# Attention scores as three float32r products of split q and k, with a new order of the groups between the steps

### What is the reference?

```python
# layer 0
xn = group_norm(x2, gn_w, gn_b)                       # 32 groups
qkv = einsum('oc,bct->bot', qkv_w, xn) + qkv_b        # 8 heads of q, k, v
weight = softmax(einsum('bct,bcs->bts', q * scale, k * scale))
a = einsum('bts,bcs->bct', weight, v)
x = (x2 + einsum('oc,bct->bot', proj_w, a) + proj_b) / sqrt(2)
# layer 1
qkv = x @ w_qkv + b_qkv
attn = softmax(q @ k.T * d_k ** -0.5)
return (attn @ v) @ w_proj + b_proj + x
```

### What was edited?

q and k are each kept as a float32r high part and a low part (the exact value minus the high part). ScalarE reads a q or k group out of PSUM twice, GpSimd subtracts. The scores are high x high + high x low + low x high, in float32r. The schedule places both proj parts in even steps, first and last, with the q, k and v groups between them, and leaves pv alone in odd steps; some groups and weight loads move by a step or two. q is held for one pair of heads at a time.

```diff
+QKV = ((0, ("v", 0, 1)), (0, ("v", 0, 2)), (1, ("v", 0, 3)), (2, ("k", 1, 0)), (3, ("k", 1, 1)), (3, ("q", 1, 0)), (4, ("v", 1, 0)), (6, ("v", 1, 1)), (6, ("q", 1, 1)),
+       (8, ("k", 2, 0)), (10, ("k", 2, 1)), (12, ("q", 2, 0)), (14, ("v", 1, 2)), (16, ("q", 2, 1)), (18, ("v", 1, 3)), (18, ("k", 3, 0)),
+       (20, ("k", 3, 1)), (20, ("q", 3, 0)), (22, ("q", 3, 1)))
 def schedule(layer):
-            step = 8 * p + 2 * quarter + 5
-            for part in range(2):
-                if step + 2 + part < STEPS - 1:
-                    items[step + 2 + part].append(("proj", p, quarter, part))
...
+    at = {(p, quarter): 8 * p + 2 * quarter for p in range(PAIRS) for quarter in range(4)}
+    for (p, quarter), scored in at.items():
+        if scored + 8 < STEPS - 1:
+            items[scored + 8].append(("proj", p, quarter, 0))
+    for step, item in QKV:
+        items[step].append(item)
+    for (p, quarter), scored in at.items():
+        if scored + 8 < STEPS - 1:
+            items[scored + 8].append(("proj", p, quarter, 1))
+        if scored + 5 < STEPS - 1:
+            items[scored + 5].append(("pv", p, quarter))
...
-        qs = sb("q_heads", [P, 2, T])
-        ks = sb("k_heads", [P, 2, T])
+        qs = sb("q_heads", [P, 2, T], F32R)
+        ks = sb("k_heads", [P, 2, 2, T], F32R)
+        qk_sum = sb("qk_sum", [P, 2, HALF])
...
+        def head_part(key, part):
+            kind, pair, half = key
+            return (qs[:, part] if kind == "q" else ks[:, part, pair % 2])[:, halves[half]]
...
 def scores(layer, step):
-                    for key in (("k", p, 0), ("k", p, 1), ("q", p, 0)):
-                        emptied(layer, key)
+                    pe.wait_ge(qk_split, 1 + max(place[layer, key] for key in (("k", p, 0), ("k", p, 1), ("q", p, 0))))
...
                 for half in range(2):
-                    for h in range(2):
-                        rows = slice(h * D, (h + 1) * D)
-                        last = nc.tensor.matmul(ps_s[(first + h) % SLOTS][:, halves[half]], qs[rows, p % 2, qb * P:(qb + 1) * P], ks[rows, p % 2, halves[half]],
-                                                start=True, stop=True)
+                    for n, (ql, kl) in enumerate(((HI, HI), (HI, LO), (LO, HI))):
+                        for h in range(2):
+                            rows = slice(h * D, (h + 1) * D)
+                            last = nc.tensor.matmul(ps_s[(first + h) % SLOTS][:, halves[half]], qs[rows, ql, qb * P:(qb + 1) * P], ks[rows, kl, p % 2, halves[half]],
+                                                    start=n == 0, stop=n == 2)
...
 def keep_qk(layer, key):
-                nc.scalar.activation((qs if kind == "q" else ks)[:, pair % 2, halves[half]], ps_m[n][:], ACT.Identity, bias=bias_at(layer, pair, "qk".index(kind)),
-                                     scale=SCALE if kind == "q" else 1.0).then_inc(small_free[n], 1)
+                nc.scalar.activation(head_part(key, HI), ps_m[n][:], ACT.Identity, bias=bias_at(layer, pair, "qk".index(kind)),
+                                     scale=SCALE if kind == "q" else 1.0)
+                if at > 1:
+                    act.wait_ge(qk_split, at - 1)
+                own(nc.scalar.activation(qk_sum[:, at % 2, :], ps_m[n][:], ACT.Identity, bias=bias_at(layer, pair, "qk".index(kind)),
+                                         scale=SCALE if kind == "q" else 1.0))
+                act.sem_inc(small_free[n], 1)
+                act.sem_inc(qk_out, 1)
...
 VectorE, each step
                     maxima(layer, 2 * step)
                     if step:
                         inverse(layer, 2 * step - 1)
                         turn(layer, 2 * step - 2)
-                    if not behind_q:
-                        for key in projections:
-                            add_projection(layer, key)
+                    for key in projections[:1]:
+                        add_projection(layer, key)
                     maxima(layer, 2 * step + 1)
                     inverse(layer, 2 * step)
-                    if behind_q:
-                        for key in projections:
-                            add_projection(layer, key)
+                    for key in projections[1:]:
+                        add_projection(layer, key)
...
 GpSimd
+            def rest_qk(layer, key):
+                pool.wait_ge(qk_out, 1).then_inc(qk_out, -1)
+                nc.gpsimd.tensor_tensor(head_part(key, LO), qk_sum[:, place[layer, key] % 2, :], head_part(key, HI).bitcast(F32), ALU.subtract).then_inc(qk_split, 1)
...
                     scale_probs(layer, 2 * step)
                     scale_probs(layer, 2 * step + 1)
+                    for key in before:
+                        if key[0] in "qk":
+                            rest_qk(layer, key)
```

More of the change, by code:

```diff
@@ L31 @@
 SHUFFLED = QUARTERS - BY_PE
+QKV = ((0, ("v", 0, 1)), (0, ("v", 0, 2)), (1, ("v", 0, 3)), (2, ("k", 1, 0)), (3, ("k", 1, 1)), (3, ("q", 1, 0)), (4, ("v", 1, 0)), (6, ("v", 1, 1)), (6, ("q", 1, 1)),
+       (8, ("k", 2, 0)), (10, ("k", 2, 1)), (12, ("q", 2, 0)), (14, ("v", 1, 2)), (16, ("q", 2, 1)), (18, ("v", 1, 3)), (18, ("k", 3, 0)),
+       (20, ("k", 3, 1)), (20, ("q", 3, 0)), (22, ("q", 3, 1)))
 def schedule(layer):
     items = [[] for _ in range(STEPS)]
-    for p in range(PAIRS):
-        for quarter in range(4):
-            step = 8 * p + 2 * quarter + 5
-            for part in range(2):
-                if step + 2 + part < STEPS - 1:
-                    items[step + 2 + part].append(("proj", p, quarter, part))
-    for step, item in ((0, ("v", 0, 1)), (1, ("v", 0, 2)), (1, ("v", 0, 3)), (2, ("k", 1, 0)),
[3 rows of a table removed]
[L48 to L53, removed]
+    at = {(p, quarter): 8 * p + 2 * quarter for p in range(PAIRS) for quarter in range(4)}
[9 more added lines that the diff above has]
+            items[scored + 5].append(("pv", p, quarter))
     return items
@@ L65 @@
 END_C = [("proj", 3, 3, 0), ("proj", 3, 3, 1), ("proj", 3, 2, 0), ("proj", 3, 2, 1)]
-WEIGHTS = [("k", 1, 0), ("q", 1, 1), ("v", 2, 3), ("v", 3, 4), ("o", 0, 5), ("k", 2, 6), ("q", 2, 8), ("o", 1, 11),
-           ("k", 3, 13), ("o", 2, 18), ("q", 3, 19), ("v", 4, 20), ("v", 5, 21), ("k", 4, 24), ("q", 4, 25), ("o", 3, 27)]
+WEIGHTS = [("k", 1, 0), ("q", 1, 1), ("v", 2, 2), ("v", 3, 3), ("o", 0, 5), ("k", 2, 6), ("q", 2, 8), ("o", 1, 11),
+           ("k", 3, 13), ("o", 2, 18), ("q", 3, 19), ("v", 4, 20), ("v", 5, 22), ("k", 4, 24), ("q", 4, 25), ("o", 3, 27)]
 def group_banks():
@@ L82, in group_banks, with qk_places @@
     return {key: n % 2 for n, key in enumerate(found for found in order if found[1][0] != "turn")}
+def qk_places():
+    order = []
+    for layer in range(LAYERS):
+        order += [(layer, key) for key in (FIRST_K, FIRST_Q, SECOND_K, SECOND_Q)]
+        order += [(layer, key) for step in schedule(layer) for key in step if key[0] in "qk"]
+    return {key: n for n, key in enumerate(order)}
 def build(nc, x, w, pm, y):
@@ L157, in build @@
         o_split = sem("o_split")
+        qk_out = sem("qk_out")
+        qk_split = sem("qk_split")
         act_own = sem("act_own")
@@ L182, in build @@
         bank = group_banks()
+        place = qk_places()
         steps = [schedule(layer) for layer in range(LAYERS)]
@@ L283, in _ @@
         def _(pe):
-            holder = {}
             def start_small(layer, key):
@@ L289, in start_small @@
                 pe.wait_ge(small_free[n], 1).then_inc(small_free[n], -1)
-                holder[n] = (layer, key)
                 return ps_m[n]
-            def emptied(layer, key):
-                if holder[bank[layer, key]] == (layer, key):
-                    pe.wait_ge(small_free[bank[layer, key]], 1)
             def project_qk(layer, key):
@@ L337, in scores @@
                 if qb == 0:
-                    for key in (("k", p, 0), ("k", p, 1), ("q", p, 0)):
-                        emptied(layer, key)
+                    pe.wait_ge(qk_split, 1 + max(place[layer, key] for key in (("k", p, 0), ("k", p, 1), ("q", p, 0))))
                 if qb == NC8 // 2:
-                    emptied(layer, ("q", p, 1))
+                    pe.wait_ge(qk_split, 1 + place[layer, ("q", p, 1)])
                 first = 2 * (layer * STEPS + step)
@@ L346, in scores @@
                 for half in range(2):
-                    for h in range(2):
-                        rows = slice(h * D, (h + 1) * D)
-                        last = nc.tensor.matmul(ps_s[(first + h) % SLOTS][:, halves[half]], qs[rows, p % 2, qb * P:(qb + 1) * P], ks[rows, p % 2, halves[half]],
-                                                start=True, stop=True)
-                        if half == 1:
-                            last.then_inc(scores_ready, 1)
+                    for n, (ql, kl) in enumerate(((HI, HI), (HI, LO), (LO, HI))):
[3 more added lines that the diff above has]
+                                                    start=n == 0, stop=n == 2)
```

(14 more changed lines are left out.)

### What does the profiler show before the change?

One profiled execution on the slowest core, in us unless ns is written; L12 is line 12 of the kernel. 1 busy time (PEld: TensorE's weight loads), 2 busy tenths in 40 slices (PEclk: granted clock), 3 DMA queues, 4 the chain that ended last, 5 costly groups with the idle time before them and its releaser, 6 DMA issues. The chain is left out here.

```text
span 484.0 us, 8495 instructions; the slowest of 8 cores (478.2 to 484.0 us)
## 1 busy us (share of the span) xinstructions
PE 449.7 (93%) x2756; PEld 293.8 (61%) x2756; DVE 368.4 (76%) x502; ACT 252.5 (52%) x437; POOL 214.4 (44%) x205
## 2 busy tenths in 40 slices
PE   0499999999999999889999999999999999988995
PEld 0377666666665665445877766666666666644584
DVE  3647776888888878888664777688888878888842
ACT  1626565555556545544642756555554655444464
POOL 1034455545545544643441545554554554345421
PEclk9999999999999999988999999999999999999899
DMA  8301789987898888889500078788888785787762
GB/s 197 109 0 20 153 166 194 219 200 166 179 206 190 189 172 203 175 197 206 132 1 2 22 179 196 177 205 197 188 199 182 172 196 129 163 187 164 177 177 101
DMA packets 30715, 76.08 MB, mean 157 GB/s; under 512 B 8656, under 2 KB 9680, under 8 KB 30672
## 3 DMA queue, kind: packets, MB, share of 16 engines
q1 hardware_dynamic: 26928, 68.73, 61.0%
q10 hardware_dynamic: 3744, 6.82, 8.1%
HBM read 10.51 MB, written 2.10 MB: 26 GB/s over the span
## 5 line engine op out<-in xcount | busy, mean ns | idle before, releaser
L773 POOL TENSOR_SCALAR probs<-probs,row_inv 128x1024 f32<-128x1024 f32 x120 | 134.8, 1123 | 201.5 <-POOLq L772 104.5
L576 DVE TENSOR_REDUCE neg_max<-ps_scores 128x1 f32<-128x1024 f32 x128 | 155.1, 1213 | 79.1 <-DVEq L575 78.5
L459 ACT ACTIVATE probs<-ps_scores,neg_max 128x1024 f32<-128x1024 f32 x120 | 134.2, 1118 | 132.4 <-ACTq L455 131.5
L592 DVE STREAM_TRANSPOSE probs_blocks<-probs 128x1024 f32<-128x1024 f32 x120 | 147.0, 1225 | 0.0
L349 PE MATMUL ps_scores<-k_heads,q_heads 64*128 64x512 f32 x512 | 132.0, 635 | 8.3 <-ACT probs L459 7.4
L380 PE MATMUL ps_small<-probs_t,v_pixels 128*64 128x256 f32 x1024 | 117.3, 382 | 0.8 <-PEq L289 0.8
L380 PEld LDWEIGHTS ps_small<-probs_t,v_pixels 128*64 128x64 f32 x1024 | 72.7, 137 | 36.1 <-issue 1.6
L349 PEld LDWEIGHTS ps_scores<-k_heads,q_heads 64*128 64x128 f32 x512 | 44.9, 189 | 58.8 <-issue 45.4
L395 PEld LDWEIGHTS ps_small<-o_hi,w_o 128*128 128x128 f32 x256 | 44.7, 193 | 37.8 <-issue 37.6
L395 PE MATMUL ps_small<-o_hi,w_o 128*128 128x256 f32 x256 | 62.3, 308 | 1.1 <-PEq L289 1.1
L317 PE MATMUL ps_small<-xs,w_k 128*128 128x512 f32 x192 | 49.1, 406 | 4.3 <-DVE xs L676 3.5
(11 more groups left out here) (63 smaller groups left out, 225.6 us busy)
## 6 DMA issues: line engine op xcount, KB each, us to landing
probs_t<-probs_blocks SPq DMA_DIRECT2D x480, 128.0 KB, 2.7
w_stage<-w ACTq DMA_DIRECT2D x26, 256.0 KB, 5.0
acc<-x SPq DMA_DIRECT2D x8, 256.0 KB, 6.2
probs_t<-w SPq DMA_DIRECT2D x4, 256.0 KB, 10.1
y<-acc SPq DMA_DIRECT2D x4, 256.0 KB, 2.1
y<-acc SPq DMA_DIRECT2D x8, 128.0 KB, 1.9
w_stage<-w SPq DMA_DIRECT2D x2, 256.0 KB, 10.1
per_partition<-pm SPq DMA_DIRECT2D x1, 20.0 KB, 7.1
```

Source lines behind the costliest of these rows:

```text
L459: nc.scalar.activation(probs_of(layer, u), ps_s[n % SLOTS][:], ACT.Exp, bias=neg_max[:, u % 2:u % 2 + 1], accum_out=row_sum[:, u % 2:u % 2 ...
L576: nc.vector.tensor_reduce(neg_max[:, u % 2:u % 2 + 1], ps_s[(2 * layer * STEPS + u) % SLOTS][:], AX_X, ALU.max, negate=True).then_inc(max_ ...
L592: done = nc.vector.transpose(blocks[g % 3][:, :, :, u % 2, u // 2 % 2, :].rearrange("p t c i -> p c t i"), probs_of(layer, u).rearrange("p ...
L773: nc.gpsimd.tensor_scalar(probs_of(layer, u), probs_of(layer, u), row_inv[:, u % 8:u % 8 + 1], 1.0, ALU.mult, ALU.mult).then_inc(probs_rea ...
```

### What were the times without the change?

| | before |
|---|---|
| median of 3 timed runs | 485.45 us (483.8 to 486.11) |
| profiled execution, span of the slowest core (core 4) | 484.0 us (other cores 478.2 to 481.9) |
| its mean granted TensorE clock | 0.983 |
| PE (TensorE matmul) busy | 449.7 us, 93% |
| DVE (VectorE) busy | 368.4 us, 76% |
| ACT (ScalarE) busy | 252.5 us, 52% |
| POOL (GpSimd) busy | 214.4 us, 44% |
| DMA, mean rate | 157 GB/s |

### What was predicted before the run?

TensorE was taken to bound the middle of both layers. From 485.5 us, 21 saved in scores, 4 added for layer starts and 3 for uneven VectorE adds gave 471 us, 8 in 10 between 459 and 482.

### Did it help?

The edit saved 2.6% of the run time.

| | before | changed |
|---|---|---|
| median | 485.45 us | 472.83 us |
| ratio, 95% interval | | 0.9741 [0.9709, 0.9772] |
| profiled span, slowest core | 484.0 us | 472.3 us (core 3) |
| PE busy | 449.7 us | 426.6 us |
| DVE busy | 368.4 us | 367.9 us |

A forecast was written before the change was run, and what follows sets the result against it.

The forecast's parts named there:

- strongest other side: Scores on TensorE: the two heads' float32r products do not pair, 1.0 us more a step, about 535 us; slower 0.10.
- The size of the saving: Scores on TensorE: 1.99 us a step falls to about 1.5, 0.45 us less, 21 us in all.
- the 46 steps: Both layers: the 46 or so steps where TensorE binds, each to save 0.45 us, 21 us together.
- The last eight steps gain little: End of each layer: the last eight steps hold few groups and gain little; no size given.
- the bound of some 5.3 us: VectorE has some 5.3 us of work in a 6.2 us step; a shorter TensorE step returns about 1.0 us at most.
- The layer starts, 2 us each: Start of each layer: GpSimd's subtractions stand before the first scores, about 2 us each, 4 in all.
- Uneven steps for VectorE, 3 us: Even steps carry both output parts: VectorE has 1.3 us of adds in one step, none in the next; 3 us charged.
- The 7 us of costs in the sum: Added to the time: 4 us for the two layer starts and 3 us for VectorE's uneven adds.

### Why the prediction of 471 us held, and which steps of it missed

**The cause of the gain.** The float32r scores carry most of the 12.6 us: they became shorter on TensorE, which binds the first 24 of the 32 steps of both layers (busy 63.29 of 64 us in the middle of layer 0). A step's scores, twelve float32r products of 64 rows, take 1.58 us where the float32 products took 1.91, and only because the two heads run side by side: with the heads kept apart by a wait they took 3.13 us and the kernel 549.8 us. With the two parts of the output projection put back to their old steps and the float32r scores kept, the kernel took 473.9 us beside 474.39 for the full change on the same chip: the place of proj adds nothing measurable to the gain. The new order with float32 scores gave 0.7% (478.75 us beside 482.25, medians of four cores). The products with the whole old order of the groups did not fit into SBUF, so their share apart from the new places of q, k and v was not measured.

**Whether the heads pair: right in kind, its price too low.** The prediction named as its strongest other side that the heads would not run side by side, 1.0 us a step more than before and about 535 us. They do run side by side; kept apart, a step's scores took 1.22 us more than before, and the kernel 549.8 us. The Trainium skill, "TensorE: Matmul & The Clock Gate", Part 3, says that products on distinct row groups of the array run concurrently; the 1.58 against 3.13 us agree.

**The size of the saving: missed.** The prediction took 1.99 us for a step's scores before and about 1.5 after, 0.45 saved. The 1.99 is the length of a record that reaches past the start of the next work; from start to start it was 1.91, and the new scores take 1.58. The saving is 0.33 us, so over the 46 steps that the prediction counted 15 us and not 21.

**"The last eight steps gain little": missed.** Steps 24 to 31 gained 4.4 and 5.8 us, the largest of all stages; between cores at full clock it was 4.3 us in each layer. With proj's old places and all else of the change these steps took 38.0 and 37.7 us at full clock, so some 2.7 to 3.1 us came with a q group that moved ahead of them (2.9 us of TensorE work) and the shorter scores, and 1.6 and 1.2 us with proj's new place. The rest is TensorE's clock. With proj's old places it stood idle 1.8 to 2.3 us at a time for exponentials, and on seven of eight cores its granted clock fell to half in the steps of layer 0, which cost 1.4 to 3 us; in the changed kernel seven of eight cores kept full clock, with idle times of at most 0.94 us. In the changed kernel VectorE binds there, as these stretches show:

```profile
core 3: us, PE busy (x) PEld busy (x) DVE busy (x) ACT busy (x) POOL busy (x), PEclk, DMA share, GB/s
...
184.00:219.00 35.00, 29.58 (x236) 20.57 (x234) 34.64 (x46) 19.53 (x37) 21.64 (x20) 1.00 0.96 212
```

VectorE is busy 34.64 of 35 us, TensorE 29.58. Seven steps take 36.44 us, 5.2 a step; the bound of some 5.3 us that the prediction read for VectorE was right.

**The layer starts, 2 us each: right for the first, wrong for the second.** GpSimd's subtractions were expected to delay the first scores of each layer. The first maximum came 2.3 us later in layer 0. With the first pair's subtractions on VectorE instead of GpSimd, 1.7 us of it went away. At layer 1 the scores waited only 0.36 us for GpSimd. The 2.2 us lost between the layers go with the new order instead: with proj's old places the stretch was 37.80 us, near the 37.44 of before, and with the new order and float32 scores it was 40.86. That the sum held there was luck. The order's end of layer 0, core 0 of the changed kernel:

```profile
219.22 0.35 PE L404 MATMUL ps_small<-o_hi,w_o 128*128 128x256 f32 x1 [0.67 <-PEq L304]
...
219.78 1.23 DVE L593 TENSOR_REDUCE neg_max<-ps_scores 128x1 f32<-128x1024 f32 x1
...
221.05 3.67 PE L389 MATMUL ps_small<-probs_t,v_pixels 128*64 128x256 f32 x32 [0.89 <-PEq L304]
...
224.65 1.09 PE L374 MATMUL ps_scores<-ident,probs_blocks 128*128 128x128 f32 x8
```

and of the kernel before:

```profile
226.17 3.67 PE L380 MATMUL ps_small<-probs_t,v_pixels 128*64 128x256 f32 x32 [0.80 <-issue]
226.40 1.22 DVE L576 TENSOR_REDUCE neg_max<-ps_scores 128x1 f32<-128x1024 f32 x1
...
229.77 1.09 PE L365 MATMUL ps_scores<-ident,probs_blocks 128*128 128x128 f32 x8
```

L304 is the wait for a small PSUM bank. In the changed kernel the second part of proj and then pv stand at it (0.67 and 0.89 us), so the first of the closing transposes on TensorE begins 4.87 us after the last row maximum, before the change 3.37 us after it. That accounts for 1.5 of the 2.2 us; on three of eight cores of the changed kernel a granted clock of 0.96 in this stretch adds to it (41.1 to 42.0 us, the others 37.6 to 39.3).

**Uneven steps for VectorE, 3 us: the sign right in one stage only.** The prediction charged 3 us for adds of proj that come two in one step and none in the next. With both proj parts in even steps, steps 8 to 24 were 1.5 and 1.1 us longer than with the parts spread, and VectorE waited 8.1 us ahead of its adds in 128 us where it had hardly waited. Steps 24 to 31 pay that back (1.6 and 1.2 us at full clock, more where the clock fell). The last stage, step 31 to the end, is 1.9 us longer than before; it was 1.4 us longer with proj's old places too, and no run shows why.

So the 471 us came from errors that cancelled: the saving in the bound steps was overstated, and the last eight steps, set aside as worth little, made it up. The 7 us of costs in the sum are near the 6.4 us lost at the start of layer 0 and at the ends of both layers, but of these only the 2.3 at the start of layer 0 stand where the prediction put them.

### What carries over to other kernels?

Read a pipelined stage from the start of its first product to the start of the next work, not from the length of a record that overlaps what follows. Three float32r products can be cheaper than one float32 product, but for a contraction of 64 that rested here on two heads on different rows running side by side, 1.58 against 3.13 us. When an order moves work away from one stage, look for it in the others: what the new place of proj gained in the last eight steps (1.6 and 1.2 us at full clock) was lost in steps 8 to 24 (1.5 and 1.1 us) and in waits for banks at the end of layer 0. And look at the granted clock of each core in a stage before its length is put down to the order of work.

### What did the runs show of the hardware?

A product of 64 rows and 512 columns in float32r took 0.26 us alone, and a pair on different rows 1.58 / 6 = 0.26 us: the partner was free. The two heads' products did not have to be written in turn for this: with three of one head written ahead of three of the other the scores still took 1.58 us.

In steps 24 to 31 of the kernel before, the changed one and the one with proj's old places TensorE's granted clock stood at full or at half (2.4 and 1.2 GHz). With proj's old places core 0's fell to half at the end of an idle time of 1.85 us, and the scores that took 1.65 us just before took 2.93 us. Such an idle time did not always bring it down: core 4 of the same run stood idle up to 2.32 us in these steps of layer 0 and kept full clock.

Weight loads hid behind products on the same rows as well. In one proj part of the changed kernel (timeline, core 3) whole-array products start 0.11 to 0.12 us apart while a load's record is 0.19 us long:

```profile
125.60 0.19 PEld L404 LDWEIGHTS ps_small<-o_lo,w_o 128*128 128x128 f32 x1
...
125.71 0.28 PE L404 MATMUL ps_small<-o_lo,w_o 128*128 128x256 f32 x1
125.72 0.30 PEld L404 LDWEIGHTS ps_small<-o_hi,w_o 128*128 128x128 f32 x2
...
125.83 0.39 PE L404 MATMUL ps_small<-o_hi,w_o 128*128 128x256 f32 x2
```

The Trainium skill, "TensorE: Matmul & The Clock Gate", Part 3, lists that a load overlaps products in flight only on different row groups; this trace differs, with a load that begins at 125.72 us, behind the start of a product at 125.71 and ahead of the next at 125.83, and the measurement decides.
